# The list of slots of a sparse expert layer: column number by ScalarE's scales and regions of a bank, flags written densely

## The edit

The column number of a pair is 8 n + g, with n the group and g = 0 to 7 its place in the group. Before, GpSimd multiplied by it, in 8 instructions a group. After, it is split. The lowest bit of g goes into ScalarE's scale of the row number (p + 1 for even g, p + 129 for odd). The rest of g picks one of three further regions of bank 7, to which `high` itself is added, unscaled (g = 2, 3, then 4, 5, then 6, 7). n is a constant scale of a second ScalarE pass. VectorE puts the five regions together with factors of 256, 512, 768 and 1024. TensorE adds group n - 1's scaled products after it has waited for group n's marks, and then group n's unscaled ones. The flags are written with the expert as the outer dimension, as TensorE reads them; the counting matmuls are issued after four of the eight chunks of row transposes instead of after all; and step 1's norm multiplies come two turns later in VectorE's order.

```diff
-        "k_number": (np.arange(TILE)[:, None] + 1).astype(f),
+        "k_number": (np.arange(TILE)[:, None] + 1 + TILE * np.arange(2)[None, :]).astype(f),
...
-        chosen = chosen_flat[:].rearrange("p (x e) -> p e x", e=E)
+        chosen = chosen_flat[:].rearrange("p (e x) -> p e x", e=E)
...
-                pick = [chosen_flat[:, n * NT * E:(n + 1) * NT * E].rearrange("p (t e) -> p t e", e=E) for n in range(2)]
+                pick = [chosen.rearrange("p e (k t) -> p k t e", k=2)[:, n] for n in range(2)]
...
+            def flag(dst):
+                by_expert = [v.rearrange("p t e -> p e t") for v in (dst, wk)]
+                return nc.vector.tensor_tensor(by_expert[0], by_expert[1], lowest.unsqueeze(1).to_broadcast([TILE, E, nt]), ALU.is_equal)
...
-            step(nc.vector.tensor_tensor(first_pick, wk, each_expert(lowest, nt), ALU.is_equal))
+            step(flag(first_pick))
...
-            step(nc.vector.tensor_tensor(second_pick, wk, each_expert(lowest, nt), ALU.is_equal))
+            step(flag(second_pick))
...
+        t_.pairs = arena_h[:, RING * GROUP * (TILE + NST):RING * GROUP * (TILE + 3 * NST)].rearrange("p (r h o n q) -> p r h o n q", r=RING, h=GROUP // 2, o=2, n=2)
+        t_.high_pairs = arena_h[:, RING * GROUP * TILE:RING * GROUP * (TILE + NST)].rearrange("p (r h o q) -> p r h o q", r=RING, h=GROUP // 2, o=2)
...
             for i in range(NCH):
+                if i == 4:
+                    rank_pe(pe, m)
                 if i >= 4:
                     pe.wait_ge(*t_.rows_sb.at(m.r * NCH + i - 3))
...
-            for bank, counted in ((5, t_.ones_h), (4, t_.rank_h)):
-                mm = nc.tensor.matmul(ps[bank][:].rearrange("p (e x) -> p e x", e=E), counted[:], chosen, start=True, stop=True)
-            mm.then_inc(t_.ranked.sem, 1)
+            nc.tensor.matmul(ps[5][:], t_.ones_h[:], chosen_flat[:], start=True, stop=True)
+            nc.tensor.matmul(ps[4][:], t_.rank_h[:], chosen_flat[:], start=True, stop=True).then_inc(t_.ranked.sem, 1)
...
                 act.wait_ge(*t_.marked.at(2 * (m.r * GROUPS + n) + 1))
-                nc.scalar.activation(t_.both[:, n % RING, :, 0, :], t_.high[:, n % RING], ACT.Copy, scale=t_.number[:, 0:1]).then_inc(t_.by_row.sem, 1)
-
-        def marks_pool(pool, m):
-
-            for n in range(GROUPS):
-                pool.wait_ge(*t_.marked.at(2 * (m.r * GROUPS + n) + 1))
-                for g_ in range(GROUP):
-                    ins = nc.gpsimd.tensor_scalar(t_.both[:, n % RING, g_, 1, :], t_.high[:, n % RING, g_, :], float(n * GROUP + g_), None, ALU.mult)
-                ins.then_inc(t_.by_column.sem, 1)
+                for odd in range(2):
+                    nc.scalar.activation(t_.pairs[:, n % RING, :, odd, 0, :], t_.high_pairs[:, n % RING, :, odd, :], ACT.Copy, scale=t_.number[:, odd:odd + 1])
+                nc.scalar.activation(t_.both[:, n % RING, :, 1, :], t_.high[:, n % RING], ACT.Copy, scale=float(n)).then_inc(t_.weighted.sem, 1)
...
                 pe.wait_ge(*t_.marked.at(2 * (m.r * GROUPS + n + 1)))
-                pe.wait_ge(*t_.by_row.at(m.r * GROUPS + n + 1))
-                pe.wait_ge(*t_.by_column.at(m.r * GROUPS + n + 1))
-                for g_ in range(GROUP):
-                    mm = nc.tensor.matmul(ps[7][:, 0:2 * NST], t_.low[:, n % RING, g_, :], t_.both[:, n % RING, g_].rearrange("p n q -> p (n q)"),
-                                          start=n == 0 and g_ == 0, stop=n == GROUPS - 1 and g_ == GROUP - 1)
-                mm.then_inc(t_.used.sem, 1)
+                if n:
+                    weighted_pe(pe, m, n - 1)
+                for g_ in range(2, GROUP):
+                    h = g_ // 2
+                    nc.tensor.matmul(ps[7][:, (h + 1) * NST:(h + 2) * NST], t_.low[:, n % RING, g_, :], t_.high[:, n % RING, g_, :],
+                                     start=n == 0 and g_ == 2, stop=False)
+            weighted_pe(pe, m, GROUPS - 1)
+
+        def weighted_pe(pe, m, n):
+            pe.wait_ge(*t_.weighted.at(m.r * GROUPS + n + 1))
+            for g_ in range(GROUP):
+                mm = nc.tensor.matmul(ps[7][:, 0:2 * NST], t_.low[:, n % RING, g_, :], t_.both[:, n % RING, g_].rearrange("p n q -> p (n q)"),
+                                      start=False, stop=n == GROUPS - 1 and g_ == GROUP - 1)
+            mm.then_inc(t_.used.sem, 1)
...
-            step(nc.vector.scalar_tensor_tensor(t_.listed_i[:], ps[7][:, NST:2 * NST], float(TILE), t_.listed[:], ALU.mult, ALU.add))
+            for n, weight_ in ((2, 2), (3, 4), (4, 6)):
+                step(nc.vector.scalar_tensor_tensor(t_.listed[:], ps[7][:, n * NST:(n + 1) * NST], float(weight_ * TILE), t_.listed[:], ALU.mult, ALU.add))
+            step(nc.vector.scalar_tensor_tensor(t_.listed_i[:], ps[7][:, NST:2 * NST], float(GROUP * TILE), t_.listed[:], ALU.mult, ALU.add))
...
         def sparse_pe(pe, m):
             rows_sparse_pe(pe, m)
-            rank_pe(pe, m)
             list_pe(pe, m)
...
         def sparse_pool(pool, m):
-            marks_pool(pool, m)
             tiles_pool(pool, m)
...
-            for n in range(NCH + 4):
+            for n in range(NCH + 6):
                 if n < NCH:
                     affine(n)
                 if 1 <= n <= NCH:
                     residual(n - 1)
-                if n >= 4:
-                    norm_mult(dve, 1, n - 4)
+                if n >= 6:
+                    norm_mult(dve, 1, n - 6)
```

More of the change, by code:

```diff
@@ L666, in metaformer @@
         t_.rank, t_.count = sb("sparse_rank", [TILE, TILE]), sb("sparse_count", [TILE, TILE])
-        t_.thresh, t_.number = sb("sparse_thresh", [TILE, NT]), sb("sparse_number", [TILE, 1])
+        t_.thresh, t_.number = sb("sparse_thresh", [TILE, NT]), sb("sparse_number", [TILE, 2])
         load("const", t_.rank[:], a["k_rank"])
@@ L1310, in metaformer @@
         t_.scaled0, t_.scaled1, t_.summed = Signal(d.bn_ready, 0), Signal(d.relu_done, NCH), Signal(g.emb_used, EMB_N // EMB_GROUP)
-        t_.by_row, t_.by_column = Signal(g.perb, 1), Signal(g.perb_sb, 1)
+        t_.weighted = Signal(g.perb, 1)
         t_.paired = Signal(v0.conv_used, CREDIT + NCH)
```

## What the kernel has to compute

```python
x = x + deform_conv(ln_c(x))                    # step 0, then batch norm and relu
t = t + moe_gated(ln_t(t))                      # step 1: sparse here
x = x + embedding_mask(ln_c(x))                 # step 2
t = t + moe_gelu(ln_t(t))                       # step 3
x = x + linear_attention(ln_c(x))               # step 4
t = t + moe_dense(ln_t(t))                      # step 5
x = x + vlad_conv(ln_c(x))                      # step 6
t = t + L3_ffn(ln_t(t))                         # step 7: sparse here

def L3_ffn(x, Wg, bg, W1, b1, W2, b2):
    top_w, top_i = top_k(xf @ Wg + bg, 2)
    top_w = softmax(top_w)
    w_dense = sum(one_hot(top_i, E) * top_w[..., None], axis=1)
    for e in range(E):
        out = out + w_dense[:, e:e+1] * (gelu(xf @ W1[e] + b1[e]) @ W2[e] + b2[e])
```

## Where the time went without the edit

| what | value |
|---|---|
| median of 3 runs | 1558.66 us |
| the profiled execution | 1562.35 us, span 1560.5 us, mean granted clock 0.848 |
| TensorE matmul busy | 1182.3 us, 76% of the span |
| VectorE busy | 811.1 us, 52% |
| ScalarE busy | 717.6 us, 46% |
| GpSimd busy | 662.1 us, 42% |
| in the chain that ended last | PE 42%, POOL 18%, DVE 13%, DMA 10%, issue 10%, ACT 7% |
| GpSimd's multiplies for the list, L772 | 128 instructions, 66.3 us busy, 4% of the chain |
| clock of 1302 to 1340 us, and of 1390 to 1530 us | 0.50, and 1.00 |

### One profiled run, no edit

One profiled execution on the slowest core, in us unless ns is written; L12 is line 12 of the kernel. 1 busy time (PEld: TensorE's weight loads), 2 busy tenths in 40 slices (PEclk: granted clock), 3 DMA queues, 4 the chain that ended last, 5 costly groups with the idle time before them and its releaser, 6 DMA issues.

```text
span 1560.5 us, 19636 instructions
## 1 busy us (share of the span) xinstructions
PE 1182.3 (76%) x5219; PEld 727.7 (47%) x5219; DVE 811.1 (52%) x1951; ACT 717.6 (46%) x1532; POOL 662.1 (42%) x733
## 2 busy tenths in 40 slices
PE   6566677655744999966689978699997792599994
PEld 2455455434433776642334444344442352466663
DVE  2788777787563333334567735355544335343333
ACT  5444333334431444446334466555567262354543
POOL 4777777777037777750000001000001005777773
PEclk9686678666665999978799999799998995799996
DMA  8778788679010111146285400200001101011115
GB/s 215 236 227 261 231 267 267 206 233 285 23 54 14 52 50 50 49 127 207 59 173 145 100 0 1 79 30 0 0 0 67 55 1 54 24 50 51 52 51 168
DMA packets 118059, 164.48 MB, mean 105 GB/s; under 512 B 23764, under 2 KB 81256, under 8 KB 117485
## 3 DMA queue, kind: packets, MB, share of 16 engines
q0 software_dynamic: 32128, 93.24, 19.4%
q1 hardware_dynamic: 85551, 69.60, 16.3%
q10 hardware_dynamic: 288, 0.52, 0.1%
HBM read 143.68 MB, written 20.54 MB: 105 GB/s over the span
## 4 chain that ended last, share of the span: by engine, by line
PE 42%; POOL 18%; DVE 13%; DMA 10%; issue 10%; ACT 7%; SPq 1%; DVEq 0%; ACTq 0%; POOLq 0%
POOL arena L2290 7%; DVE spare L2020 5%; POOL arena_h L772 4%; DMA arena<-x_rows,sparse_index 4%; PE bank L821 4%; PE bank L1056 3%; PE bank L838 3%; PE bank L1066 3%; PE bank L1061 3%; POOL arena L945 3%; PE bank L603 3%; PE bank L597 3%; PE bank L229 3%; POOL y_rows L950 3%; PE bank L239 2%
## 5 line engine op out<-in xcount | busy, mean ns | idle before, releaser
L2290 POOL DMA_INDIRECT arena<-quad_table,index x256 | 250.5, 979 | 88.0 <-issue 73.7
L2020 DVE SCALAR_TENSOR_TENSOR spare<-arena,corner,spare 128x128 f32<-128x128 f32 x768 | 225.8, 348 | 74.3 <-ACT spare L1574 67.3
L821 PE MATMUL bank<-wbig,arena 128*128 x426 | 170.8, 510 | 0.0
L950 POOL DMA_INDIRECT y_rows<-scaled,sparse_index x142 | 144.1, 1015 | 57.9 <-issue 39.6
L945 POOL DMA_INDIRECT arena<-x_rows,sparse_index x142 | 138.0, 972 | 48.3 <-issue 35.0
L1470 PE MATMUL bank<-hid,deform_w 128*128 128x128 f32 x558 | 116.6, 396 | 42.8 <-ACT hid L1584 42.8
L838 PE MATMUL bank<-wbig,hid 128*128 (+1 forms) x994 | 134.7, 276 | 0.0
L772 POOL TENSOR_SCALAR arena_h<-arena_h 128x71 bf16<-128x71 bf16 x128 | 66.3, 534 | 157.9 <-DVE arena_h L758 153.1
L1470 PEld LDWEIGHTS bank<-hid,deform_w 128*128 128x128 f32 x558 | 108.6, 299 | 52.5 <-ACT hid L1584 52.5
L1574 ACT ACTIVATE spare<-arena,corner 128x128 f32<-128x128 f32 x256 | 85.2, 395 | 101.5 <-DMA arena<-quad_table,index 77.6
L1464 PE MATMUL bank<-ident,spare 128*128 128x128 f32 x279 | 57.5, 339 | 89.6 <-DVE spare L2020 89.5
(11 more groups left out here) (326 smaller groups left out, 2311.6 us busy)
## 6 DMA issues: line engine op xcount, KB each, us to landing
arena<-gates_dram SPq DMA_DIRECT2D x5, 2048.0 KB, 13.9
arena<-gates_dram SPq DMA_DIRECT2D x5, 1280.0 KB, 13.2
wbig<-_L_conv_embedding_inputs SPq DMA_DIRECT2D x16, 392.0 KB, 7.2
quad_table<-rowmaj SPq DMA_DIRECT2D x16, 256.0 KB, 4.8
arena<-quad_table,index POOLq DMA_INDIRECT x256, 3.8
x_rows<-rowmaj SPq DMA_DIRECT2D x16, 256.0 KB, 2.3
xpad<-y_rows SPq DMA_DIRECT2D x16, 256.0 KB, 3.9
flat<-y_rows SPq DMA_DIRECT2D x16, 256.0 KB, 4.0
```

The costliest lines, as they stand in the source:

```text
L821: mm = nc.tensor.matmul(ps[1 + 2 * part + j % 2][:, 0:wide], t_.x[:, j % 2], wbig[:, at], start=True, stop=True)
L950: nc.gpsimd.indirect_dma_start(out=m.y_rows, out_offset=row, in_=t_.y[:, j % SCATTER_RING], in_offset=None, bounds_check=2 * N - 1, oob_is ...
L2020: ins = nc.vector.scalar_tensor_tensor(dst, src, w, dst, ALU.mult, ALU.add)
L2290: nc.gpsimd.indirect_dma_start(out=quads(u, k), out_offset=None, in_=d.table[t // IT], in_offset=row).then_inc(d.gathered[u][k // 3], 16)
```

## A guess before measuring

GpSimd's multiplies were taken to bound the list of slots, VectorE, ScalarE and TensorE overlapping afterwards. 40.4 - 1.6 + 4 + 2.5 = 45.3 us less gives 1513.4 us, range 1505 to 1525 us.

## Timing with the edit

New time over old: 0.969, so faster.

The kernel after takes 1512.24 us (median of 4 runs, 1511.08 to 1515.11) against 1560.12 us before: ratio 0.969, 95% interval 0.967 to 0.972, faster. The profiled execution took 1513.06 us, its span is 1511.3 us, and the mean granted clock is 0.858 (0.848 before).

What follows compares the result with a forecast made beforehand.

Steps and rivals of the forecast that it cites:

- GpSimd's multiplies set the length of the list: Second sparse layer, first mark to bank read: GpSimd busy 35.58 of 37.7 us with 64 multiplies, VectorE and TensorE waiting.
- VectorE would set it afterwards: List without GpSimd: VectorE starts a group every 1.8 us; counted 1.9 us a group, 17.5 us a layer.
- ScalarE's three passes: List, per group: two half passes and a whole one, estimated at 1.8 us, overlapping the other engines.
- had each cost 0.78 us like a whole one: Case in the list: half passes as dear as whole ones, 2.5 us a group, 1523 us; no separate chance given.
- TensorE's fourteen matmuls: List, per group: fourteen matmuls, six of them half as wide, estimated at 1.7 us.
- behind the last mark: End of the list: the last group's scales and matmuls, counted at 2.3 us.
- three more reads of the bank: After the list: reads at 0.23 us and a gap cost 0.8 us a layer, 1.6 in both.
- the earlier counting and the dense flags: Router to first mark: 1.7 us less VectorE idling, 0.3 us less in the flags' product, 4 us in both layers.
- the later norm multiplies: Norm: they fill VectorE's 4.28 us wait with ready work, saving 2.5 us, once.
- nothing else takes the place of the saved time: After the list: the shortened chain ends in a gather needing only the index, so nothing else should replace it.
- The opposite way: Expert tiles: lower TensorE clock stretches matmuls by 50 us, ending at 1563 us; no separate chance, slower overall 0.01.

## Afterwards

### Why the prediction was right

The main cause of the outcome is that GpSimd left the list of slots: with the new way to build the list alone the kernel took 1521.15 us, 0.975 of the time before, and with everything but that 1556.19 us, 0.997. With GpSimd's eight multiplies a group moved to ScalarE and nothing else changed it took 1517.51 us, 0.972. The list, from VectorE's first mark (one of its two comparisons for a group) to its first read of the bank, shrank from 37.7 to 17.0 us in each of two layers.

- That GpSimd's multiplies set the length of the list, and that VectorE would set it afterwards: right. Predicted were 17.5 us a layer at 1.9 us a group; measured are 16.99 us at 1.80 us. ScalarE's three passes took 1.52 us (1.8 estimated), since neighbouring passes overlap, with the two half passes at 0.96 us together; had each cost 0.78 us like a whole one, ScalarE would have set the pace. TensorE's fourteen matmuls took some 1.5 us (1.7 estimated), and 2.53 us passed behind the last mark (2.3 estimated).
- That three more reads of the bank cost 0.8 us a layer: right, 0.78 us.
- That the earlier counting and the dense flags give 2.0 us a layer: 1.9 us, but put together otherwise. VectorE's wait fell by 2.1 us, not 1.7, and its product with the flags by 0.37 us. The prediction left out that writing flags with the expert outermost takes 0.62 us instead of 0.42, twice, and reading the first ones 0.59 instead of 0.43: some 0.55 us given back. With the counting moved but the flags as before, the stretch took 14.9 us; with both, 14.1 us; before, 16.0.
- That the later norm multiplies give 2.5 us: 2.3 us in the two profiles. VectorE's wait before the first norm multiply fell from 4.28 to 1.23 us. The stretch took 28.4 to 29.2 us in five profiles with the old order and 26.6 to 27.0 us in three with the new one.
- That nothing else takes the place of the saved time: right. The stretch from the first gather of layer 7 to the end took 218.8 and 219.2 us. The opposite way, a lower clock in the expert tiles behind a shorter pause, did not happen; the 50 us that the prediction put on it rest on no row. The view of engine times by stretch, for the 50 us behind the first gather of layer 7 and the 140 us after them, in the kernel after (us, busy times with counts, clock, DMA share, GB/s):

```profile
1289.77:1339.60 49.83, 42.81 (x244) 28.98 (x245) 20.28 (x46) 22.96 (x53) 33.54 (x34) 0.89 0.15 43
1339.60:1479.60 140.00, 130.72 (x810) 92.29 (x809) 52.80 (x108) 69.18 (x161) 104.60 (x106) 1.00 0.17 50
```

The same stretches had 0.91 and 1.00 before. TensorE stays at the lower level, 0.50 or 1.2 GHz, all through the list, as before, and comes up in the tiles.

What the prediction leaves open is why GpSimd is so slow here, and whether the split of the column number is needed to move the work. It is not: with the eight multiplies a group moved to ScalarE as they were, the kernel took 1517.51 us (the list 17.17 us), no slower than with the split alone (1521.15 us). Nor is it enough to give GpSimd fewer instructions: with GpSimd keeping one pass a group in the kernel after, the time was 1522.18 us and the list 20.4 us.

What GpSimd costs here has two parts. The timeline of VectorE's marks in one group of the kernel before, and GpSimd's multiplies in the view of the chain that ended last:

```profile
1311.00 0.75 DVE L758 TENSOR_TENSOR arena_h<-sparse_count_h,sparse_slot 128x568 bf16<-128x568 bf16 x1 [2.93 <-PE bank L782]
1311.67 1.26 DVE L759 TENSOR_TENSOR arena_h<-sparse_count_h,sparse_slot 128x1024 bf16<-128x1024 bf16 x1
```

```profile
1311.18 0.83 POOL arena_h L772
...
1312.07 1.12 POOL arena_h L772
...
1313.71 0.40 POOL arena_h L772
```

A multiply takes 0.40 us with VectorE silent. The two that ran into the marks took 0.83 and 1.12 us, and each ended 0.26 us after its mark (1312.01 after 1311.75, 1313.19 after 1312.93): beside marks GpSimd gets through one multiply a mark (in the first three groups, whose marks run without a pause, five multiplies in 5.07 us). With VectorE and GpSimd made to take turns (1573.07 us, 1.008 of the time before), a layer's multiplies added up to 26.9 us, with the gaps between groups, and the list took 44.0 us; in the kernel before the multiplies took 35.58 us. So an estimated 8.7 us of a layer's 20.7 are GpSimd held up by VectorE's marks. Without them the list would last some 29.0 us, still 12.0 us more than the 17.0 measured without GpSimd, and that is GpSimd's own slowness. No kernel here runs GpSimd beside a VectorE that leaves it alone, so this division is worked out and not measured.

The Trainium skill, in "SBUF — State Buffer", section "Who interferes with whom", says that VectorE and GpSimd share a pair of ports as an exclusive lock, and that a VectorE instruction with two inputs in SBUF contends with a GpSimd instruction that reads SBUF. Both marks are such instructions, and the multiplies above, which end only after their mark, agree with it, as does VectorE's first mark of 1.20 instead of 0.75 us beside a GpSimd pass of 2.22 us. By the same section ScalarE has ports of its own; its passes ran beside VectorE's marks with the marks at 0.74 and 1.22 us, undisturbed.

The medians differ by 47.9 us, and the changed stretches hold 45.9. The remainder is as large as the spread between runs: the time of step 0, which the change does not touch, differs by 2.4 us between the two profiles.

### What to carry to other kernels

When elementwise work on GpSimd runs beside VectorE operations with two inputs in SBUF, compare one and the same instruction beside VectorE and with VectorE silent, and not the averages of stretches: its own rate can change too, as it did here after the fourth group. If it ends only once VectorE's operation has ended, the two engines are hardly parallel; here the work was better on ScalarE, even as many small instructions. Try the plain move before a cleverer arithmetic: alone, the split into bits gave nothing over it and cost three more reads of a bank. (No run has the plain move together with the new flags and order.) And when a layout is made dense for one reader, add up what its writer and its other readers then pay.

### What the hardware showed that was not expected

- Eight ScalarE copies of 128 x 71 elements, each 0.245 us long, take 1.30 us back to back, while eight GpSimd multiplies of the same size take 3.0 us with VectorE silent (3.4 to 3.6 us in the first four groups) and 4.2 us beside it (4.86).
- TensorE reads a bf16 moving operand with its 512 columns 16 bytes apart at less than half the speed of a dense one: at a granted clock of 0.50 two counting matmuls start 0.88 us apart with the flags as before and 0.39 us with dense flags. In the kernel before they ran at a granted clock of 1.00 and still started 0.88 us apart (1293.14 and 1294.02 us), so the higher clock gave this read nothing. No run has dense flags at 1.00.
- VectorE pays for steps too: 256 flags 0.42 us in the old order and 0.62 in the new one, and the product of 512 flags 1.06 us with a step of 16 bytes, 0.69 us dense.

The last two fit what the Trainium skill, in "Advanced Engine Details and Errata", section "Memory Cachelines", says: SBUF is read and written by lines of 16 bytes, and an access that goes to another line each time pays. The slow cases here are those with steps of 16, 32 and 128 bytes; that the line is the cause was not tried by itself, with a step of 4 or 8 bytes.
